# Loads of the next stage issued inside the stage before it, in a kernel of attention and routed experts

**Profiler page.** How to read it: one execution, slowest core, us unless ns; L and a number is a source line. 1 busy time by engine, 2 the same in 40 slices (tenths; PEclk the granted TensorE clock), 3 DMA queues, 4 the chain that set the end, 5 groups by cost and what they waited for, 6 DMA issues and landing times. The chain is left out here.

```text
span 1590.6 us, 36229 instructions
## 1 busy us (share of the span) xinstructions
PE 1425.0 (90%) x9827; PEld 926.3 (58%) x9847; DVE 1226.8 (77%) x4455; ACT 740.2 (47%) x1720; POOL 411.8 (26%) x447
## 2 busy tenths in 40 slices
PE   7899969999999999999999984789996499969997
PEld 4566636666666666666666652556664265636665
DVE  5877659999999999999999973678886455514444
ACT  2344425655555555555555550223333277733232
POOL 2454510000000000000000000467776200057773
PEclk9999979999999999999999995677665699989998
DMA  5855453333433343333332314976562444445552
GB/s 179 291 194 177 158 152 99 87 98 86 125 86 99 86 125 86 99 86 99 86 99 86 98 53 133 208 256 223 192 217 80 135 145 143 142 126 170 169 170 91
DMA packets 167134, 216.17 MB, mean 136 GB/s; under 512 B 22176, under 2 KB 123184, under 8 KB 167088
## 3 DMA queue, kind: packets, MB, share of 16 engines
q1 hardware_dynamic: 124496, 167.90, 35.9%
q10 hardware_dynamic: 31920, 28.06, 5.3%
q0 software_dynamic: 10672, 19.68, 4.6%
HBM read 133.17 MB, written 85.28 MB: 137 GB/s over the span
## 5 line engine op out<-in xcount | busy, mean ns | idle before, releaser
L826 ACT ACTIVATE att_prob<-att_t 128x512 f32<-128x512 f32 (+3 forms) x1024 | 401.5, 438 | 317.1 <-PE att_t L757 313.4
L695 DVE CUSTOM_DVE_ANT_0 att_scaled<-att_s,att_table 128x512 f32<-128x512 f32 (+3 forms) x1024 | 460.1, 473 | 16.4 <-PE att_s L741 16.4
L754 PE MATMUL att_t<-ident,att_shifted 128*128 128x128 f32 x2560 | 419.3, 277 | 15.8 <-DVE att_shifted L706 15.3
L706 DVE TENSOR_SCALAR att_shifted<-att_scaled,att_top 128x512 f32<-128x512 f32 (+3 forms) x1024 | 350.7, 370 | 0.0
L754 PEld LDWEIGHTS att_t<-ident,att_shifted 128*128 128x128 f32 x2560 | 297.4, 141 | 77.6 <-issue 35.1
L741 PE MATMUL att_s<-att_K,att_Q 96*128 96x512 bf16 (+3 forms) x1024 | 247.9, 304 | 14.2 <-DMA att_K<-k_d 14.2
L757 PE MATMUL att_t<-att_future,att_identb 128*128 128x128 bf16 x1024 | 224.1, 219 | 0.0
L668 POOL COPY att_V<-V_all 128x256 f32 (+1 forms) x64 | 25.7, 402 | 698.6 <-PE att_o L770 698.6
L770 PE MATMUL att_o<-att_prob,att_V 128*32 128x512 f32 (+3 forms) x2048 | 190.3, 444 | 1.3 <-ACT att_ctxT L804 1.3
L1676 POOL DMA_INDIRECT merge_routed<-done_d,slot x128 | 126.3, 986 | 196.6 <-POOLq L1463 157.9
L741 PEld LDWEIGHTS att_s<-att_K,att_Q 96*128 96x128 bf16 x1024 | 77.0, 98 | 149.3 <-issue 81.4
(11 more groups left out here) (155 smaller groups left out, 1716.6 us busy)
## 6 DMA issues: line engine op xcount, KB each, us to landing
ctx_d<-att_ctxT ACTq DMA_DIRECT2D x64, 256.0 KB, 2.0
q_d<-proj_part SPq DMA_DIRECT2D x32, 384.0 KB, 2.5
k_d<-proj_part SPq DMA_DIRECT2D x32, 384.0 KB, 2.6
att_Q<-q_d SPq DMA_DIRECT2D x64, 192.0 KB, 3.0
att_K<-k_d SPq DMA_DIRECT2D x64, 192.0 KB, 3.4
exp_rows<-region_d ACTq DMA_DIRECT2D x39, 256.0 KB, 2.8
done_d<-exp_y SPq DMA_DIRECT2D x39, 256.0 KB, 2.2
proj_x<-in_x SPq DMA_DIRECT2D x16, 512.0 KB, 4.9
```

Source lines behind the costliest of these rows:

```text
L695: last = nc.vector.tensor_tensor_reduce(scaled[:, r, c:c + w], s_ps[r][:, c:c + w], table[:, g, h, N - w:N], 1.0, 0.0, ALU.mult, ALU.max, ...
L706: last = nc.vector.tensor_scalar(shifted[:, r, c:c + w], scaled[:, r, c:c + w], 0.0, top[:, r, i:i + 1], ALU.max, ALU.subtract)
L754: last = nc.tensor.matmul(t_ps[u % 2][:, c:c + P], shifted[:, u % SLOTS, c:c + P], ident[:, :], start=True, stop=c not in diagonal, is_tra ...
L826: nc.scalar.activation(out, src, ACT.Exp).then_inc(exped, 1)
```

**Timings so far.**

| | us |
|---|---|
| median of three runs | 1588.75 |
| profiled execution | 1592.37 |
| its span | 1590.6 |
| TensorE busy | 1425.0 (90%) |
| VectorE busy | 1226.8 (77%) |
| ScalarE busy | 740.2 (47%) |
| GpSimd busy | 411.8 (26%) |

**Computes.**

```python
h = _layernorm(x) * (1 + ca) + sa
q, k, val = (proj(W) for W in (Wq, Wk, Wv))          # of h
scores = relu(einsum('bhqd,bhkd->bhqk', q, k)) * R_hat
scores = where(causal, -inf, scores)
attn = softmax(scores / sqrt(hd))
x = x + ga * (ctx(attn, val) @ Wo + bo)
h = _layernorm(x) * (1 + cb) + sb
scores = sigmoid(h @ gate_w.T); _, sel = top_k(scores + expert_bias, 2)
# each token goes to its two experts, scaled by its score: square(relu(. @ up)) @ down
x = x + gb * (routed(h, sel) + square(relu(h @ shared_w_up.T)) @ shared_w_down.T)
```

**Patch.** The rooms of attention's Q, K and table are set up ahead of `project` in memory of their own, and their first loads (table of the first head group, Q and K of steps 0 and 1) are issued by SyncE ahead of the stores of projection's last two batches. `V_all` now lies in `X_all`, the room of the residual stream. Its rows from 8 to 41 serve as rooms for what `feed` needs for batches 0 and 1 (x, numerators, inverses, modulation, gates, Wo), once the steps of attention that read V from them are over. SyncE issues these loads at the end of its list in `attend`. The sums are loaded one batch at a time by GpSimd in attention's last 13 steps, and the last three batches' in `feed`; VectorE inverts batches 0 and 1, then 2 to 12, behind its last step of attention, and 13 to 15 in `feed`. The waits for the stores go from the end of a stage to each engine's start in the next. Some semaphores and small tiles are shared or dropped. `feed` loads batches 2 and 3 into its own rings, which are free.

```diff
+class Ahead:
+
+
+    def __init__(self, kit, X_all):
+        self.x = [X_all[:, 8 + T * b:8 + T * (b + 1), :] for b in range(2)]
+        self.num = [X_all[:, 16 + T * b:16 + T * (b + 1), :].rearrange("p (k j) d -> p k (j d)", k=KD) for b in range(2)]
+        self.inv = [X_all[:, 24 + T * b:24 + T * (b + 1), :].rearrange("p (k j) d -> p k (j d)", k=KD) for b in range(2)]
+        self.mod2 = [X_all[:, 32 + 2 * b:34 + 2 * b, :] for b in range(2)]
+        self.ga = [X_all[:, 36 + b, :] for b in range(2)]
+        self.Wo = X_all[:, 38:40, :]
+        self.gabo = [X_all[0:1, 40 + b, :] for b in range(2)]
...
+        self.last_row = 41
+        self.parts = [(0, 2), (2, B - 3), (B - 3, B)]
...
+    def load_qk(self, sp, dram, hq, b, s):
+        half = hq % (HQ // KD)
+        for name, buf, mid, low in (("q", self.Q, 1, 2), ("k", self.K, 0, 0)):
+
+            def stack(first, last):
+                return dram[name][b, hq // (HQ // KD), first:last].rearrange(
+                    "r (d e h) n -> (r d) e (h n)", e=HQ // KD, h=G)[:, half, :]
+            sp.dma_start(buf[0:48, s, :], stack(0, PARTS)).then_inc(self.qk_in[s], 16)
+            sp.dma_start(buf[48:80, s, :], stack(mid, mid + 2)).then_inc(self.qk_in[s], 16)
+            sp.dma_start(buf[80:96, s, :], stack(low, low + 1)).then_inc(self.qk_in[s], 16)
...
+    def projected(self, eng):
+
+        for s in range(2):
+            eng.wait_ge(self.qk_out[s], 16 * (B // 2) * 2 * KD)
+
+    def attended(self, eng):
+
+        for s in range(2):
+            eng.wait_ge(self.ctx_out[s], 16 * (STEPS // 2))
...
+    def first_attention_loads(self, sp, dram):
+
+        sp.wait_ge(self.rate_out, 16)
+        self.load_table(sp, dram, 0, 0)
+        for b in range(2):
+
+            sp.wait_ge(self.qk_out[b], 16 * 2 * KD)
+            self.load_qk(sp, dram, 0, b, b)
...
+    def load_inv(self, sp, dram, b, sem, to, first_two=False):
+        inv_rows = dram["inv"].rearrange("b (h n) -> b h n", n=N)
+
+        for part in (0,) if first_two else (1, 2):
+            sp.wait_ge(self.inv_out[part], 16)
+        for k in range(KD):
+            sp.dma_start(to[:, k, :], inv_rows[b, k * 8:(k + 1) * 8, :].unsqueeze(1).to_broadcast([8, HD, N])
+                         ).then_inc(sem, 16)
+
+    def load_mod(self, sp, dram, b, sem, to):
+        sp.dma_start(to, dram["rows"][b, 2:4, :].partition_broadcast(P)).then_inc(sem, 16)
+
+    def first_feed_loads(self, sp, a, dram, v_ready):
+
+        sp.wait_ge(v_ready, self.last_row + 1)
+        sp.dma_start(self.Wo, a["Wo"].rearrange("(k p) n -> p k n", p=P)).then_inc(self.w_in, 16)
+        for b in range(2):
+            self.load_ga(sp, dram, b, self.ga_in[b], self.ga[b], self.gabo[b])
+
+            sp.wait_ge(self.ctx_out[b], 16 * ((HQ - 1) * B // 2 + 1))
+            self.load_num(sp, dram, b, self.num_in[b], self.num[b])
+            self.load_x(sp, a, b, self.x_in[b], self.x[b])
+            self.load_mod(sp, dram, b, self.mod_in[b], self.mod2[b])
+        self.store_inv(sp, dram, 0)
+        for b in range(2):
+            self.load_inv(sp, dram, b, self.num_in[b], self.inv[b], first_two=True)
+        self.store_inv(sp, dram, 1)
+
+    def load_sums(self, pool, dram, b):
+
+        n = (HQ - 1) * B + b
+        pool.wait_ge(self.ctx_out[n % 2], 16 * (n // 2 + 1))
+        heads = dram["ctx"].rearrange("b g h r n -> b (g h) r n")
+        pool.dma_start(self.den[:, b, :], heads[b, :, HD, :].rearrange("h (c n) -> h c n", c=8)
+                       ).then_inc(self.den_in[0 if b < 2 else 1 if b < B - 3 else 2], 16)
+
+    def invert(self, nc, dve, part):
+
+        first, last = self.parts[part]
+        dve.wait_ge(self.den_in[part], 16 * (last - first))
+        nc.vector.reciprocal(self.den[:, first:last, :], self.den[:, first:last, :]).then_inc(self.den_done, 1)
+
+    def store_inv(self, sp, dram, part):
+        first, last = self.parts[part]
+        sp.wait_ge(self.den_done, part + 1)
+        sp.dma_start(dram["inv"].rearrange("b (p n) -> p b n", p=P)[:, first:last, :], self.den[:, first:last, :]
+                     ).then_inc(self.inv_out[part], 16)
...
                 for b in range(B - XR, B):
+                    if b == B - 2:
+                        ahead.first_attention_loads(sp, dram)
                     store(b, b % 2)
 
                 first_of["sync_end"](sp)
-                for s in range(2):
-                    sp.wait_ge(stored[s], 16 * (B // 2) * M)
...
-                load_table(0, 0)
-                load(0, 0, 0)
-                load(0, 1, 1)
+                    ahead.load_table(sp, dram, hq, s)
+
                 load_table(1, 1)
+                ahead.projected(sp)
...
-                for s in range(2):
-
-                    sp.wait_ge(stored[s], 16 * (STEPS // 2))
+                ahead.first_feed_loads(sp, a, dram, v_ready)
...
+                ahead.projected(pool)
...
+                last = STEPS - B + 3
+                pairs(pool, 1, last, step)
+                for n in range(last, STEPS):
+                    if n < STEPS - 1:
+                        step(n, n % 2)
+                    ahead.load_sums(pool, dram, n - last)
...
+                ahead.projected(dve)
...
                 shift(STEPS - 1, NU - 1)
+                for part in range(2):
+                    ahead.invert(nc, dve, part)
...
+        def landed(eng, b, s, first, ring, amount):
+
+            if isinstance(b, int) and b < 2:
+                eng.wait_ge(first[b], amount)
+            else:
+                eng.wait_ge(ring[s], (b // 2) * amount)
...
-                for b in range(2):
-                    load_sums(b, S["den_in"])
-                weights(Wo, "Wo", S["w_in"])
-                for b in range(2):
-                    load_ga(b, b)
-                    load_num(b, b)
-                    load_x(b, b)
-                store_inv(0, 2, 1)
-                for b in range(2):
-                    load_inv(b, b)
-                for b in range(2):
-                    load_mod(b, b)
+                ahead.attended(sp)
+                weights(Wo, "Wo", S["w_in2"])
                 weights(gateT, "gateT", S["w_in2"])
                 broadcast(ebias, "bias", S["w_in2"])
-                for b in range(2, B):
-                    load_sums(b, S["den_in2"])
-                store_inv(2, B, 2)
                 for b in range(2, 4):
                     load_num(b, b % 2)
+                    load_ga(b, b % 2)
+                ahead.store_inv(sp, dram, 2)
+                for b in range(2, 4):
                     load_inv(b, b % 2)
-                    load_ga(b, b % 2)
                 steps(sp, step)
...
+                for b in range(B - 3, B):
+                    ahead.load_sums(pool, dram, b)
+                ahead.attended(pool)
...
-                dve.wait_ge(S["den_in"], 32)
-                nc.vector.reciprocal(den[:, 0:2, :], den[:, 0:2, :]).then_inc(S["den_done"], 1)
...
-                dve.wait_ge(S["set_up"], 5)
-                dve.wait_ge(S["w_in"], 16)
-                for b in range(2):
-                    gated_out(b, b)
+                ahead.attended(dve)
+                dve.wait_ge(ahead.w_in, 16)
                 for b in range(2):
                     normalise(b, b)
-
-                dve.wait_ge(S["den_in2"], 16 * (B - 2))
-                nc.vector.reciprocal(den[:, 2:B, :], den[:, 2:B, :]).then_inc(S["den_done"], 1)
-                dve.wait_ge(S["w_in2"], 32)
+                    gated_out(b, b)
+                ahead.invert(nc, dve, 2)
+                dve.wait_ge(S["set_up"], 5)
+                dve.wait_ge(S["w_in2"], 48)
...
+        X_all = kit.sb("X_all", [P, B * T, D])
+        ahead = Ahead(Kit(nc, ctx, "ahead_"), X_all)
         with ExitStack() as inner:
-            V_all = Kit(nc, inner, "").sb("V_all", [P, STEPS, T * G * HD])
-            project(nc, a, keep, dram, V_all)
-            if stages >= 3:
-                attend(nc, a, keep, dram, V_all)
-        if stages >= 4:
-            X_all = kit.sb("X_all", [P, B * T, D])
-            up = kit.sb("up", [P, KD, E, len(HT) * P], BF16)
-            down = kit.sb("down", [P, len(HT), E, D], BF16)
-            plan = Plan(Kit(nc, ctx, "plan_"))
-            feed(nc, a, keep, dram, X_all, (up, down), plan)
-            if stages >= 5:
-                experts(nc, a, keep, dram, (up, down), plan)
-                merge(nc, a, keep, dram, X_all, out)
+            room = Kit(nc, inner, "")
+            ahead.sums(room)
+            with ExitStack() as rooms:
+                ahead.rooms(Kit(nc, rooms, ""))
+                project(nc, a, keep, dram, X_all, ahead)
+                attend(nc, a, keep, dram, X_all, ahead)
+            up = room.sb("up", [P, KD, E, len(HT) * P], BF16)
+            down = room.sb("down", [P, len(HT), E, D], BF16)
+            plan = Plan(Kit(nc, inner, "plan_"))
+            feed(nc, a, keep, dram, X_all, (up, down), plan, ahead)
```

(59 more changed lines are left out.)

111 lines of the change are left out of this document (61 added, 50 removed).

**After the run.** New time over old: 0.9743, so faster.

The changed kernel takes 1548.20 us, the median of four runs (1542.86 to 1550.13); the kernel before took 1589.97 us beside it (1587.99 to 1595.16). The ratio is 0.9743, with a 95% interval of 0.9719 to 0.9767: 41.8 us less. It was forecast at 1552 us, within 1542 to 1566. The profiled execution has a span of 1548.4 us against 1590.6.

What follows compares the result with a forecast made beforehand. The prediction took attention as bound by VectorE and the gain as lying in two seams where all engines wait for loads. 8.5 + 29.5 - 2 = 36 us less gave about 1552 us, range 1542 to 1566.

Steps and rivals of the forecast that it cites:

- Attention's pace doesn't change: In attention: bound by VectorE, busy 723.3 of 724 us; the change adds only DMA issues on nearly idle GpSimd.
- The way to a slower kernel: Attention's last 13 steps: GpSimd's loads of sums each hold VectorE up some 3.5 us, ending about 1600 us; slower 0.02.
- The first seam, 8.5 us: Projection to attention: start hangs only on k_d stores and GpSimd's constants, about 211.4 instead of 219.9 us; gain 8.5 us.
- The first product, 19 us earlier: Start of feed: inverses reloaded by about 955 us, so numerator times inverse runs at about 955.5 instead of 974.6.
- The residual 29 us and the third product 30 us earlier: Early feed: first residual at about 962 instead of 990.8 us, third product near 970 to 974 instead of 1004.2.
- the denominators' chain: Attention to feed: inverses of the first two batches computed at about 945.6 us, stored, reloaded and there by about 955.
- Feed keeps its pace, less 2 us for collisions: Later feed: pace unchanged as its transfers move along; 2 us taken off for collisions of the packed early loads.

**Why the prediction was right, and where its terms were off.**

**The cause.** The kernel became 41.8 us faster (ratio 0.9743) because waits for loads are gone or shorter: at two stage boundaries, called seams here, where hardly any engine had work, and at the fifth of feed's 16 batches, where VectorE waited. The first seam, from projection to attention, gives some 8 us: with only its early loads put back the kernel took 1554.31 us, ratio 0.9790. The early loads and inversions of the second seam, from attention to feed, give some 22 us: with all of them put back the kernel took 1571.95 us, ratio 0.9890, and the last of the 16 products of numerators and inverses came 22.2 us later than with the change. The remaining 11 us come from what that kernel still has of the change: by the last product it was 10.8 us ahead of the old one, with the first seam counted out. It keeps the batches 0 and 1 in rows of the residual stream, so that batches 2 and 3 find feed's own pairs of buffers (its rings) empty, it issues the numerators and gates of 2 and 3 ahead of the inverses' store, and its waits for the last stores stand at each engine's start in the next stage.

**Attention's pace doesn't change: right.** The danger was that GpSimd's 13 loads of sums slow VectorE in attention's last steps. From the first scores to the last matmuls on the probabilities it is 727.5 us before (219.92 to 947.45) and 727.6 after (212.68 to 940.29). The way to a slower kernel, 1600 us by 3.5 us a step, didn't occur at all; the 3.5 us stood on no row of the old trace.

**The first seam, 8.5 us: right.** Nothing but the landing of the last stores of K (`k_d`) and GpSimd's constants behind it was to hold attention's start. So it is: from the issue of those stores to the first scores it was 14.57 us and is 6.04.

**The first product, 19 us earlier: too much.** It was forecast 2.5 us behind the landing of the last context store, held by the reload of the inverses, and that store at its old 2.2 us from issue to landing. Counted from the first scores the product came at 754.7 us before and at 738.9 after, 15.9 us earlier. The step that failed is the landing of the context stores: the last of them took about 7.8 us (issued by 943.69, landed at about 951.5), with the reload of the inverses issued from 940.01 to 942.56 in front of it, and the product waited for it. With the inversion moved back into feed, where no reload is in front, the stores landed in under 2 us and VectorE entered feed 5.9 us sooner, yet the first product came 2.7 us later. The other profiles agree: in the four executions with the reload ahead of the last two context stores these took 6.8 to 7.9 us, in the four without it 2.1. The inverses' second store (352 KB, at 942.75) goes out together with them in those four, and no run separates it from the reload. So the loss is real, but the early inversion is still worth more. The Trainium skill, page "DMA: Bandwidth & Descriptors", section "Issuing engines are not separate DMA queues", says that transfers started by different engines run on the same 16 DMA engines and interleave. The trace agrees: the reload is on SyncE's queue and the store on ScalarE's, and the store took 7.8 us instead of the median 2.0.

**The residual 29 us and the third product 30 us earlier: the order right, the size a little high.** From the first scores, the residual came 24.2 us earlier and the third product 27.9. The first miss carries on here: 3 of the 5 us at the residual are the late context store. The forecast for the third product wasn't of one piece: its times, 970 to 974, are 30 to 34 us ahead of the old 1004.2, while the sum took 29.5. In the same count, with the first seam's gain taken out, it ran at 976.3.

**The parts of the second seam.** The forecast spoke mostly of the denominators' chain (sums, reciprocal, store, reload). Put back alone, it cost 16 us (1560.79 us, ratio 0.9845) by the ratios and 13 by the medians. The other loads (Wo, gates, numerators, x, modulation) were about as dear: put back alone they cost 14 and 11 us (1558.91 us, ratio 0.9830). The numerators then need 6.1 us to land, VectorE computes the last inverses only behind the second product, and their store goes out at 967.77 against 957.31. In the traces the two parts cost 13.1 and 11.7 us at the third product and 10.0 and 8.3 at the last.

**Feed keeps its pace, less 2 us for collisions: wrong in sign.** This term was mis-sized. From the third product to the last it was 186.0 us before and 180.9 after, a gain of 5.1 us instead of a loss of 2; a second profile of the changed kernel has 179.0, and the five variants with a part put back have 177.4 to 179.7. The old kernel's fifth product waited 7.4 us for inverses whose loads SyncE issued 5.6 us behind the experts' weights; the changed kernel doesn't wait there, and for 2.5 us at the sixth product (in its second profile not at all). In the changed kernel's trace these loads of batch 4 are issued at 971.04 us, in the middle of the weights' issues (969.20 to 972.67). With all early loads and inversions of the second seam put back it is the same: 24.7 us from the third to the fifth product against 33.9 before, while TensorE's granted clock was no higher (0.58 and 0.69 of full speed against 0.70 and 0.61).

**The sum.** 8.5 + 27.9 + 5.1 = 41.5 us, where 36 were forecast (8.5 + 29.5 - 2). One term was 1.6 too large and the other 7 too small. The two misses have opposite signs, so part of the closeness of 1552 to 1548.2 us is luck.

**What stays open.** The empty rings, the new order of SyncE's list and the waits moved to each engine's start weren't separated, so how the 10.8 us divide between them isn't known. That the weights' loads are what stretches the issues is read from their neighbourhood in time; no run moved the weights, and before them SyncE had put more loads of its own on its queue in the old kernel (numerators, inverses and gates of batches 2 and 3, one x and one modulation from 994.48 on) than in the variant. How far the two parts of the second seam overlap isn't settled either: by the ratios their sum of 30 us is above the 23 that both together cost, at the third product 24.8 stands against 23.9, and at the last product their 18.3 are below the 22.2.

**What to carry to other kernels.**

At a stage boundary, follow the chain of store, landing, reload and first use back to the first instruction that could have been issued earlier, and look for rooms whose last reader is already through; here two seams of 14 and 26 us of waiting gave 41 us, as the loads behind them moved up too. Price such a seam to the point at which the next stage runs steadily, not to its first instruction: 15.9 us at the first product had become 27.9 at the third. And check what else is in flight when the early loads are issued, on other engines' queues too: here the last context store took 7.8 instead of 2.2 us beside the early reload and store of the inverses, and the loads issued behind the experts' weights cost the old kernel a wait of 7.4 us.

**What the runs showed of the hardware that wasn't expected.**

**The issue of a load can take several microseconds by itself.** In the old kernel two loads of numerators are issued in 1.28 us at 994.48 and in 5.64 us at 1007.60, behind the weights; one load of modulation needed 8.33 us at 1023.25.

**The granted clock at the start of feed isn't the same in two executions of one kernel.** Windows over the changed kernel's first profile and its second one; the columns are window, length, busy time (instructions) of TensorE, its weight loads, VectorE, ScalarE and GpSimd, then the granted clock, the DMA share and GB/s:

```profile
952.00:959.00 7.00, 5.38 (x10) 3.02 (x10) 4.50 (x5) 0.00 (x0) 1.56 (x11) 0.50 0.53 143
959.00:972.00 13.00, 11.61 (x51) 7.38 (x50) 9.56 (x23) 1.07 (x2) 6.29 (x7) 1.00 0.56 170
```

```profile
952.00:959.00 7.00, 6.13 (x11) 3.48 (x12) 4.00 (x6) 0.00 (x0) 0.81 (x6) 0.50 0.66 154
959.00:972.00 13.00, 13.00 (x27) 6.86 (x27) 7.62 (x21) 0.00 (x0) 4.22 (x4) 0.59 0.56 162
```

In the first, TensorE goes from the level of 1.2 GHz to that of 2.4 at about 959 us, after some 5 us of matmuls; in the second it does so only at about 969.7, after 17 us of matmuls without a pause (from 952.87 on). The pair of bias matmuls takes 2.04 us at the lower level and 1.12 at the higher. The third product follows the first scores by 756.3 and 757.6 us, the fifth by 782.4 and 786.7, the last by 937.2 and 936.7. So the difference is gone by the end; what made and undid the 4.3 us at the fifth product isn't known.

**VectorE's recorded durations vary without an effect on the stage.** Groups of instructions of the changed kernel, the accumulator reads of attention, in its first profile and its second; the last columns are busy us and mean ns, then idle us:

```profile
L796 DVE DVE_READ_ACCUMULATOR2_ANT att_top<- 128x1 f32 x1024 | 94.1, 92 | 0.0
```

```profile
L796 DVE DVE_READ_ACCUMULATOR2_ANT att_top<- 128x1 f32 x1024 | 74.0, 72 | 0.0
```

In the other experiments the mean lay between 73 and 153 ns, while the time from the first scores to the issue of the last context stores was 730.0 to 730.2 us in all eight profiles. A difference of 20 ns in the mean of such a group between two profiles is no evidence for a cost.
